# Side work of ScalarE one slot later in a software-pipelined token tower

## The diff under test

The calls that issue ScalarE's side work get the slot number less one, so that each such piece stands one slot later in ScalarE's order. The exponentials of chunks and the evictions of finished units (`unit_out`) stay. On TensorE the similarities go from slot 34 to 35, and the three groups of transposes of rows from slots 40, 42, 44 to 40, 43, 46; ScalarE's copies of them go to slots 42, 45, 48. VectorE's order is untouched.

```diff
+LATER = 1
 ATT_SLOTS = (9, 22, 35, 48)
@@ TensorE, front
-                if s == 34:
+                if s == 35:
                     pe.wait_ge(S["xnT_ok"], b + 1)
                     wait(pe, S["gkv_ok"], b - 1)
                     wait(pe, S["gweight_ok"], b)
@@ TensorE, tail
-                if s in (40, 42, 44):
-                    n = (s - 40) // 2
+                if s in (40, 43, 46):
+                    n = (s - 40) // 3
@@ ScalarE, tail
-                if s in (41, 43, 45):
-                    n = (s - 41) // 2
+                if s in (41, 44, 47):
+                    n = (s - 41) // 3
                     act.wait_ge(S["rows_tr"], ROW_GROUPS * t + n + 1)
@@ ScalarE, window
-                    if Gp and s == 14:
+                    if Gp and s == 14 + LATER:
                         gather_out(t)
                     if F:
-                        front(s, t + 1)
-                        early(s, t + 2)
+                        front(s - LATER, t + 1)
+                        early(s - LATER, t + 2)
                     if Tl:
-                        tail(s, t)
+                        tail(s - LATER, t)
                     if Cc:
-                        attend(s, t - 9)
+                        attend(s - LATER, t - 9)
```

## The computation

```python
h = tok(x, spans, emb_table, ...)                       # embedding, three rounds of span composition
h = h + attn(layernorm(h), time_w, Wk, Wv, Wr, Wo)      # RWKV-like mixing along 128 tokens
# product-key memory, 8 heads, 64 x 64 keys:
q = (x @ Wq_pk).reshape(b, n, 2, HEADS, 32)
sim = einsum('pbnhd,pkhd->pbnhk', q, pk_keys)           # "similarities": 2 sides x 8 heads x 64 keys
scores, idx = top_k(sim, 16)                            # per side
final_scores, final_idx = top_k(sums of pairs, 16)
w = softmax(final_scores)
k = sum(w * keys_table[ind]);  v = sum(w * values_table[ind])
att = softmax(causal(q2 @ k.T));  out = (att @ v) @ Wo
h = h + out
```

## Where the time went without the edit

| what | value |
|---|---|
| time, median of 3 runs | 11929.17 us (11911.66 to 11932.24) |
| the profiled execution's own time | 11928.46 us |
| its span | 11926.7 us |
| TensorE matmul (PE) busy | 10918.2 us, 92% |
| VectorE (DVE) busy | 10573.2 us, 89% |
| ScalarE (ACT) busy | 5873.2 us, 49% |
| GpSimd (POOL) busy | 4934.7 us, 41% |
| granted TensorE clock, mean | 0.993 of full speed |

### One profiled run, no edit

How to read it: one execution, slowest core, us unless ns; L and a number is a source line. 1 busy time by engine, 2 the same in 40 slices (tenths; PEclk the granted TensorE clock), 3 DMA queues, 4 the chain that set the end, 5 groups by cost and what they waited for, 6 DMA issues and landing times.

```text
span 11926.7 us, 217639 instructions
## 1 busy us (share of the span) xinstructions
PE 10918.2 (92%) x47096; PEld 6158.9 (52%) x47979; DVE 10573.2 (89%) x45616; ACT 5873.2 (49%) x13725; POOL 4934.7 (41%) x5411
## 2 busy tenths in 40 slices
PE   6379999999999999999999999999999999999997
PEld 5244555555555555555555555555555555555554
DVE  2599999999999999999999999999999999999963
ACT  1134555555555555555555555555555555555553
POOL 6454343444434344443434434344443444434320
PEclk9999999999999999999999999999999999999997
DMA  5145444454444445444444544445454454444441
GB/s 124 30 111 129 117 122 118 114 131 116 121 117 123 121 114 129 116 119 118 121 124 113 127 117 119 119 117 127 113 124 116 114 131 116 120 116 124 121 115 41
DMA packets 1401199, 1379.41 MB, mean 116 GB/s; under 512 B 680979, under 2 KB 1256952, under 8 KB 1351160
## 3 DMA queue, kind: packets, MB, share of 16 engines
q1 hardware_dynamic: 1259512, 1089.41, 36.9%
q0 software_dynamic: 141056, 284.50, 9.3%
HBM read 1188.68 MB, written 202.13 MB: 117 GB/s over the span
## 4 chain that ended last, share of the span: by engine, by line
DVE 36%; PE 32%; issue 16%; SPq 5%; DMA 5%; ACT 3%; POOL 2%; DVEq 1%; another core or an unknown queue 1%; ACTq 0%; POOLq 0%
PE ps_o L732 14%; DVE W L1178 8%; PE ps L721 5%; PE ps L715 4%; DVE hot_s L1448 3%; DMA kv_c<-kv_d 3%; SPq L388 2%; PE ps_g L748 2%; DVE hot_s L1457 2%; DMA rows_d<-rowsT_s 2%; ACT E L934 2%; DVE parts_s L1475 2%; PE ps_c L845 1%; PE ps_c L833 1%; DVE pair_hot L1400 1%
## 5 line engine op out<-in xcount | busy, mean ns | idle before, releaser
L1178 DVE SCALAR_TENSOR_TENSOR W<-ps,E 128x512 f32<-128x512 f32 x6144 | 4183.0, 681 | 830.6 <-PE ps L721 497.1
L592 POOL DMA_INDIRECT scratch_s<-pick_d,gidx x4096 | 4304.3, 1051 | 1160.9 <-issue 1049.5
L934 ACT ACTIVATE E<-ps 128x512 f32<-128x512 f32 x6144 | 3546.5, 593 | 1976.9 <-PE ps L715 1822.5
L732 PE MATMUL ps_o<-W,table_s 128*128 128x512 f32 x8192 | 4171.0, 593 | 3.5
L588 POOL TENSOR_TENSOR order_p<-order_p 128x1 f32<-128x1 f32 x1024 | 374.1, 365 | 5202.3 <-DVE gidx L1481 5160.5
L715 PE MATMUL ps<-scratch_s,sel_s 128*128 128x512 bf16 x6068 | 2299.3, 379 | 125.9 <-DVE W L1178 43.0
L721 PE MATMUL ps<-scratch_s,sel_d 128*128 128x512 bf16 x5337 | 2042.2, 383 | 350.6 <-ACT E L934 225.7
L732 PE MATMUL ps_o<-W,scratch_s 128*128 128x512 f32 x4096 | 2079.8, 592 | 0.4
L748 PEld LDWEIGHTS ps_g<-gweight,scratch_s 128*128 128x128 f32 x8192 | 1391.5, 195 | 1313.2 <-issue 1234.4
L732 PEld LDWEIGHTS ps_o<-W,table_s 128*128 128x128 f32 x8192 | 1557.3, 190 | 633.7 <-issue 50.8
L721 PEld LDWEIGHTS ps<-scratch_s,sel_d 128*128 128x128 bf16 x6144 | 737.9, 120 | 1695.0 <-ACT E L934 939.8
(11 more groups left out here) (247 smaller groups left out, 13060.4 us busy)
## 6 DMA issues: line engine op xcount, KB each, us to landing
scratch_s<-rows_d SPq DMA_DIRECT2D x3072, 128.0 KB, 5.1
table_s<-tab_d SPq DMA_DIRECT2D x256, 1024.0 KB
scratch_s<-tab_d SPq DMA_DIRECT2D x128, 1024.0 KB, 5.4
rows_d<-rowsT_s SPq DMA_DIRECT2D x128, 768.0 KB
scratch_s<-pick_d,gidx POOLq DMA_INDIRECT x4096
kv_c<-kv_d SPq DMA_DIRECT2D x128, 512.0 KB
kv_d<-kv_out SPq DMA_DIRECT2D x192, 256.0 KB
kv_d<-kv_g SPq DMA_DIRECT2D x128, 128.0 KB, 1.9
```

The lines of the kernel that those rows point to most:

```text
L592: g.indirect_dma_start(picks[:, h, n, :], None, pick_d[h], bass.IndirectOffsetOnAxis(gidx[:, par, at:at + 1], 0)).then_inc(S[f"pick{h}_in{ ...
L732: mm(PO[:, :], table_of(j), W[:, j % WD, :], start=c == 0, stop=c == CHUNKS - 1).then_inc(S["pv_done"], 1)
L934: a(E[:, j % ED, :], PS[j % PSN][:, :], ACT.Exp).then_inc(S["exp_ready"], 1)
L1178: v.scalar_tensor_tensor(W[:, j % WD, :], PD[j % PDN][:, :], float(TOPK), E[:, j % ED, :], op0=ALU.is_lt, op1=ALU.mult).then_inc(S["weight ...
```

## Timing with the edit

Slower: a run takes 0.68% more time than it did.

| what | before | after |
|---|---|---|
| time, median of 8 runs each | 11920.11 us (11911.28 to 11932.24) | 12000.77 us (11985.15 to 12022.31) |
| ratio after to before | | 1.0068, 95% interval 1.0057 to 1.0079 |
| the profiled execution's span | 11926.7 us | 11991.7 us |
| mean granted TensorE clock | 0.993 | 0.981 |

The account below looks back on a forecast made before the run. The prediction took ScalarE's order to be part of the bound, with TensorE and VectorE taking turns. A quarter of VectorE's 61 us per 1000, 15 us, gave about 180 us over 11.9 ms: 11750 us, range 11560 to 11910.

Parts of the forecast that it names:

- What bounds the kernel: Steady windows: TensorE busy 949, VectorE 935 of 1000 us, taking turns through ScalarE, where ready exponentials stand behind unfinished side work.
- One pair of rows: In one window the attention scaling's wait for the reciprocal held ScalarE 2.69 us; some slots later VectorE idled 1.08 us.
- The size of that gain: VectorE's waits before the mask, 61 of 1000 us, are the upper bound; a quarter, 15, returns, about 180 us overall.
- The step that failed: Similarities and row copies, moved to later slots, keep about their distances to TensorE and should cost nothing.
- The way to a slower kernel that the prediction named: Results needed in their slot of use: six points in some 130 windows, each 0.4 us net loss, about 12240 us; unlikely.

## Looking back

### Why the prediction was wrong

The prediction was 11750 us, a gain of 1.5%. The kernel took 12001 us, a loss of 0.7%.

**What bounds the kernel.** The prediction said that TensorE and VectorE take turns and that the handover runs through ScalarE, which often waits for VectorE with an exponential behind it. That held. In 10400 us of steady work, TensorE's matmuls waited 252 us for exponentials before (217.3 at the test, 34.5 at the scores) and 74 us after. But most of this came back as waits for VectorE's masks, which rose from 153 to 282 us: with ScalarE out of the way, VectorE is the one that TensorE waits for.

One pair of rows doesn't bear out what the prediction read from it. It put a wait of ScalarE of 2.69 us beside an idle stretch of VectorE of 1.08 us before a test, some slots later. The test that VectorE waited for stood behind side matmuls of TensorE itself (L772 and L826), and the exponential that belongs to it had ended at 5577.11:

```profile
5577.27 0.43 PE L772 MATMUL ps_a<-wo_a,rwT 64*128 64x64 f32 x2
5577.54 0.61 PE L826 MATMUL ps_c<-wo_f,kv_c 64*128 64x64 f32 x4
5578.08 0.39 PE L721 MATMUL ps<-scratch_s,sel_d 128*128 128x512 bf16 x1
```

**The size of that gain.** The prediction took a quarter of VectorE's waits before the mask, 15 of 1000 us, about 180 us over the kernel. The stall described below hides this gain. With it taken away in both kernels, by issuing the loads of `xnT_c` and `kv_c` earlier, the later side work together with the later similarities brought 151 us (11875 to 11724 us), and VectorE stood idle for 50 instead of 60 of 1000 us (2000 to 11000 us). So the estimate was near, but it is not what the user of the change gets.

**The step that failed** is "the similarities and row copies keep about their distances to TensorE and should cost nothing". It looked at the distances to TensorE alone. ScalarE's copy of rows has another reader: SyncE's queue, which stores the rows and, in every second window, waits for that store before it issues 17 loads of rows and tables, and behind them the load of `kv_c`, the keys and values for the next attention. The third copy went from slot 45 to 48, and the store with it. From the issue of the store to the matmul that needs `kv_c` there were 25.6 us before (median of 59 windows), and only 23.0 us in the changed kernel when TensorE was ready for it. In the window looked at TensorE waited 2.9 us there, its granted clock fell from 1.00 to 0.50, and the next 4.2 us of work took 7.45 us. In 10400 us the kernel before had 38 such waits, 42.1 us in all, with six stretches at a clock of 0.50, 20 us in all; the changed kernel had 59 waits, 151.5 us, with 57 such stretches, 283 us.

**The main cause, shown.** With SyncE's loads of `xnT_c` and `kv_c` issued ahead of the last nine loads and nothing else altered, the changed kernel took 11741 instead of 12001 us, and the clock was back at 0.993 from 0.981. The same reordering gave the kernel before only 55 us. So about 205 us of the changed kernel's time is a loss through this load that the change added, more than the 71 to 81 us by which it ended up slower. It comes mostly from the rows: with the rows alone moved the kernel took 12208 us against 11930, and with the rows alone put back the changed kernel took 11838.

**What of it was the rows and what the side work.** With the rows put back, the early load was worth 114 us (11838 to 11724) instead of 260. So 146 of the 205 us are the rows', and 59 us come with the later side work and similarities. Those don't bring TensorE to the matmul sooner: it was ready 25.7 us after the store. But SyncE issued `kv_c` 18.8 us after the store instead of 18.1, as its last loads of rows took longer to issue, and 57 waits with 81.5 us were left. What made these issues longer stays open. With the load early the side work is worth 151 us, with it late 92 us (11930 to 11838).

**A cost of the rows that has nothing to do with `kv_c`** is small in the changed kernel: 17 us with the load early (11724 to 11741). With ScalarE's other side work as before it is 51 us (11875 to 11926), and TensorE waits 65 us more for exponentials.

**The way to a slower kernel that the prediction named**, results that come in the same slot as their use, did not decide the time: the changed kernel with the rows put back has all of them for the moved side work and is 92 us faster than the kernel before. The similarities were not moved alone, so their own share stays open.

The Trainium skill, "TensorE: Matmul & The Clock Gate", section "HAM oscillation — how this bites in real kernels", describes a kernel in which waits for DMA put TensorE back to the lower clock, so that the work after each wait runs slow. This case's trace agrees, with 2.9 us of waiting, a clock of 0.50 behind it, and 3.2 us lost in slow matmuls.

The Trainium skill, "DMA: Bandwidth & Descriptors", section "Queues, rings and completion order", says that on each DMA engine the descriptors of one ring are consumed in their order. No run here shows this by itself: with nine loads fewer ahead of it, `kv_c` was also issued 12.0 instead of 18.9 us after the store, which is enough to remove waits of up to 4.1 us.

### What to carry to other kernels

When an instruction is moved in one engine's order, follow every semaphore it raises, the DMA queue's waits too, and then everything that the queue issues behind that wait: the victim may be a load for another stage of the pipeline. Look for loads with little lead over their use. Here TensorE was ready 7.5 us after the issue of `kv_c` (median), and it already had to wait in 38 of 59 windows; 0.6 us less of lead with the rows put back, and 2.8 us less with the whole change, made the waits 81.5 and 151.5 us from 42.1. Measure a change of order with such a stall both present and removed: here one part of the change was worth 92 or 151 us, and the whole was a loss of 71 us or a gain of 134 us, by the place of one load.

### What the runs showed of the hardware

A single wait of TensorE of 2.9 us was followed by some 7 us at a granted clock of 0.50 (1.2 GHz), in which scores matmuls of 128x512 bf16 stood at 0.63 instead of 0.38 us; the slow work cost about as much (3.2 us) as the wait.

Shorter waits can be enough. In the changed kernel 57 of 59 waits for `kv_c`, from 1.3 to 4.1 us, were followed by a stretch at 0.50. In the kernel before it was six of 38, and those six were 1.3 to 2.7 us long, while others of up to 2.4 us left the clock at 1.00. One of the six, of 1.30 us, with the clock at 0.50 some 2 us behind it:

```profile
4676.27 1.16 PE L814 MATMUL ps_c<-xnT_c,wq_t 64*128 64x128 f32 x8 [1.30 <-DMA kv_c<-kv_d]
```

```profile
4679.00:4680.00 1.00, 1.00 (x2) 0.34 (x1) 1.00 (x8) 0.18 (x1) 0.00 (x0) 0.50 0.93 377
```

So what a stall costs is not in proportion to its length, and its length alone doesn't tell whether the clock falls.
